# Value products by token, with one sum column a head, and the attention turned before its projection

**Profile.** One profiled execution on the slowest core, in us unless ns is written; L12 is line 12 of the kernel. 1 busy time (PEld: TensorE's weight loads), 2 busy tenths in 40 slices (PEclk: granted clock), 3 DMA queues, 4 the chain that ended last, 5 costly groups with the idle time before them and its releaser, 6 DMA issues.

```text
span 390.6 us, 11987 instructions; the slowest of 8 cores (384.0 to 390.6 us)
## 1 busy us (share of the span) xinstructions
PE 322.6 (83%) x4712; PEld 220.1 (56%) x4712; DVE 294.5 (75%) x683; ACT 205.3 (53%) x466; POOL 172.7 (44%) x416
## 2 busy tenths in 40 slices
PE   1298877977799999999999848979999897889974
PEld 1154443654478777665665524766676555556753
DVE  2204753888889999987899975998998988987831
ACT  1144333433299988244333311858888443368862
POOL 2310311274677767600122450664554346696341
PEclk9999998999999999999999987989999999999999
DMA  7453333245554465525545565402342445554000
GB/s 206 165 138 98 84 88 85 69 120 123 130 122 85 109 140 128 122 69 124 117 109 150 124 130 128 110 20 70 80 111 70 107 132 124 123 123 117 21 15 20
DMA packets 20935, 41.09 MB, mean 105 GB/s; under 512 B 2704, under 2 KB 12560, under 8 KB 20752
## 3 DMA queue, kind: packets, MB, share of 16 engines
q1 hardware_dynamic: 20016, 39.26, 41.1%
q10 hardware_dynamic: 864, 1.06, 1.0%
HBM read 35.07 MB, written 5.24 MB: 103 GB/s over the span
## 4 chain that ended last, share of the span: by engine, by line
PE 41%; DVE 23%; issue 10%; DMA 10%; POOL 9%; ACT 3%; DVEq 2%; SPq 1%; ACTq 1%; POOLq 0%
PE ps_scores L668 8%; PE ps_scores_t L801 7%; DVE row_max L979 6%; DMA k_dram<-k_ctx 5%; PE ps_sums L738 5%; DVE shifted L985 4%; PE ps_hidden L709 3%; PE ps_sums L743 3%; DVE recip L993 3%; DMA causal<-in_c_causal 3%; PE ps_wide L765 3%; PE ps_hidden L792 2%; PE ps_back L721 2%; POOL pre_rstd L474 2%; PE ps_wide L763 2%
## 5 line engine op out<-in xcount | busy, mean ns | idle before, releaser
L979 DVE TENSOR_REDUCE row_max<-ps_scores 128x8 f32<-128x512 f32 x112 | 76.4, 682 | 32.2 <-PE ps_scores L679 20.0
L633 ACT ACTIVATE probs<-ps_scores_t 128x512 f32<-128x512 f32 x112 | 64.6, 597 | 49.0 <-PE ps_scores_t L801 48.5
L985 DVE TENSOR_TENSOR shifted<-ps_scores,row_max 128x512 f32<-128x512 f32 x112 | 77.4, 691 | 3.9
L801 PEld LDWEIGHTS ps_scores_t<-ident,shifted 128*128 128x128 f32 x448 | 48.0, 141 | 50.5 <-issue 46.6
L801 PE MATMUL ps_scores_t<-ident,shifted 128*128 128x128 f32 x448 | 72.1, 284 | 1.7 <-DVE shifted L985 1.2
L668 PE MATMUL ps_scores<-k_slots,q_rows 64*64 64x512 f32 x448 | 63.5, 631 | 8.6 <-issue 3.1
L993 DVE RECIPROCAL recip<-ps_sums 128x128 f32<-128x128 f32 x56 | 52.6, 938 | 1.0 <-PE ps_sums L743 1.0
L738 PE MATMUL ps_sums<-probs,v_wide 128*32 128x64 f32 x1792 | 37.1, 223 | 14.4 <-issue 12.3
L471 POOL TENSOR_TENSOR pre_var_eps<-pre_mean_var,eps 128x1 f32<-128x1 f32 x32 | 6.1, 190 | 96.0 <-DVE pre_mean_var L900 96.0
L738 PEld LDWEIGHTS ps_sums<-probs,v_wide 128*32 128x32 f32 x1792 | 29.1, 110 | 24.6 <-issue 22.0
L524 POOL TENSOR_SCALAR v_wide<-v_ctx,parity 128x128 f32<-128x128 f32 x64 | 38.1, 607 | 0.1
(11 more groups left out here) (102 smaller groups left out, 535.9 us busy)
## 6 DMA issues: line engine op xcount, KB each, us to landing
k_slots<-k_dram SPq DMA_DIRECT2D x56, 512.0 KB, 4.8
k_dram<-k_ctx SPq DMA_DIRECT2D x32, 64.0 KB, 4.4
k_dram<-k_self SPq DMA_DIRECT2D x24, 64.0 KB, 1.8
w_mlp<-in_w_mlp SPq DMA_DIRECT2D x3, 512.0 KB, 6.4
k_dram<-zeros SPq DMA_DIRECT2D x2, 512.0 KB, 10.6
rows<-in_rows SPq DMA_DIRECT2D x1, 1024.0 KB, 8.3
w_qo<-in_w_qo SPq DMA_DIRECT2D x7, 128.0 KB, 4.7
w_ctx<-in_w_ctx ACTq DMA_DIRECT2D x1, 512.0 KB, 7.0
```

The lines of the kernel that those rows point to most:

```text
L633: nc.scalar.activation(probs[:, 4 * u:4 * u + 4, :], ps_scores_t[:, u, :] .rearrange("p (h t) -> p h t", t=P), ACT.Exp, scale=SCALE).then_ ...
L801: ins = nc.tensor.transpose(ps_scores_t[:, u, q * P:(q + 1) * P], shifted[:, n % 2, u, q * P:(q + 1) * P], ident[:, :])
L979: v.tensor_reduce(row_max[:, SLOTS * u:SLOTS * (u + 1)], ps_scores[:, u, :].rearrange("p (n k) -> p n k", k=LEN), AX_X, ALU.max).then_inc( ...
L985: v.tensor_tensor(shifted[:, n % 2, u, :].rearrange("p (n k) -> p n k", k=LEN), ps_scores[:, u, :].rearrange("p (n k) -> p n k", k=LEN), r ...
```

**Starting point.**

| what | value |
|---|---|
| the profiled execution's own time | 392.4 us |
| span of its slowest core | 390.6 us |
| spans of all cores | 384.0 to 390.6 us |
| TensorE matmul busy | 322.6 us, 83% |
| VectorE busy | 294.5 us, 75% |
| ScalarE busy | 205.3 us, 53% |
| GpSimd busy | 172.7 us, 44% |
| of that the spreading of context values | 38.1 us |
| chain that ended last | PE 41%, DVE 23%, issue 10%, DMA 10%, POOL 9% |

**Task.**

```python
h = _ln(x)
qkv = (h @ Wqkv + bqkv).reshape(Bx, Nx, 3, H, D)          # H = 16, D = 8
a = _sdpa(q, k, v).reshape(Bx, Nx, C)                     # softmax(q k^T / sqrt(D)) v
x = x + (a @ Wos + bos)
h = _ln(x)
q = (h @ Wq + bq).reshape(Bx, Nx, H, D)
kv = (context @ Wkv + bkv).reshape(Bx, Mx, 2, H, D)
a = _sdpa(q, k, v).reshape(Bx, Nx, C)
x = x + (a @ Woc + boc)
h = _ln(x)
x = x + (jax.nn.gelu(h @ W1 + b1, approximate=True) @ W2 + b2)
```

**Patch.** The roles in the value product are exchanged: 32 tokens of a pair of heads are the stationary operand, and the values with a column of ones a head (2 x 9 = 18 columns) move past them. There are 32 such products a unit, 4 column tiles for each of 8 pairs, in place of 16 with values and 8 with ones. The result has tokens on the partitions and 9 columns a head, the ninth the sum, so 16 reciprocals a token are enough; the multiplication reads them repeated over the 8 channels. The attention then has to be turned by a matmul with the identity and copied by ScalarE before its projection. The turn joins those of the phase, and the projection moves from ahead of the turns to behind the value products. The values of context and of self-attention are stored with zeros and ones already in place, so GpSimd's spreading goes; the tiles are cleared once at the start by VectorE, and each context value tile is copied by two instructions of 64 rows in place of one of 128.

```diff
-VALUES = -1
+VALUES = ATTN_TURN = -1
...
 def turns_of(j):
 
     return [(part, n) for part, n, there in (
-        (H_PART, j + TURN_IN, exists(j + TURN_IN)), (MLP_PART, j + MLP_TURN, has_mlp(j + MLP_TURN))) if there]
+        (H_PART, j + TURN_IN, exists(j + TURN_IN)), (MLP_PART, j + MLP_TURN, has_mlp(j + MLP_TURN)),
+        (ATTN_PART, j + ATTN_TURN, exists(j + ATTN_TURN))) if there]
...
-        v_ctx = sb("v_ctx", [P, STREAMS, len(CROSS), SEQS_OF_PAIR, DIM // 2])
-        v_wide = sb("v_wide", [P, RING, SEQS_OF_PAIR, HEADS // 2, GROUP])
-        ones_wide = sb("ones_wide", [P, 2, GROUP])
-        parity = sb("parity", [P, 2])
+        v_ctx = sb("v_ctx", [P, STREAMS, SEQS_OF_PAIR, len(CROSS), HEADS // 2, V_PAIR])
+        v_self = sb("v_self", [P, RING, SEQS_OF_PAIR, HEADS // 2, V_PAIR])
         k_slots = sb("k_slots", [P, RING, SLOTS, P])
         zeros = sb("zeros", [P, K_ROW])
         k_dram = nc.dram_tensor("k_dram", (DRAM_RING, (P + 1) * K_ROW), F32).ap()
         row_max = sb("row_max", [P, HEADS])
         shifted = sb("shifted", [P, 2, HALVES, 512])
         probs = sb("probs", [P, HEADS // 2, P])
-        recip = sb("recip", [P, P])
-        attn_t = sb("attn_t", [P, 2, P])
-        turned = sb("turned", [P, 2, 2, P])
+        recip = sb("recip", [P, HEADS])
+        attn = sb("attn", [P, DIM])
+        turned = sb("turned", [P, 2, 3, P])
...
+        def heads_of(wide, e):
+
+            rows = wide[64 * e:64 * e + 64]
+            return rows.rearrange("p (g x) -> p g x", x=V_PAIR)[:, :, V_HEAD * e:V_HEAD * e + HD]
+
+        def own_v(f):
+            return v_self[:, f, :, :, :].rearrange("p b j x -> p (b j x)")
+
+        def context_v(s):
+            return v_ctx[:, s, :, :, :, :].rearrange("p b n j x -> p (b n j x)")
+
+        def by_head(cols):
+            return cols.rearrange("p (g d) -> p g d", d=HD)
...
-                def spread_values(n):
-
-                    c, layer = n % RING, layer_of(n)
-                    if n == CROSS_FIRST:
-                        pool.wait_ge(wide_cleared, 1)
-                        pool.wait_ge(ones_ready, N_ONES)
-                    pool.wait_ge(pv_ready.sem, pv_ready.at(n - RING))
-                    pool.wait_ge(ctx_copied, ctx_taken(ctx_step(CTX_V, None, stream_of(n))))
-                    src = v_ctx[:, stream_of(n), CROSS[layer], :, :].rearrange("p b c -> p (b c)")
-                    for e in range(2):
-                        pool.tensor_scalar(v_heads(c, e), by_group(src), parity[:, e:e + 1], None, ALU.mult) \
-                            .then_inc(ctx_v_ready.sem, 1)
...
                         for e in range(2):
-                            ins = nc.scalar.copy(v_heads(c, e, slice(64 * e, 64 * e + 64)),
-                                                 by_group(ps_wide[64 * e:64 * e + 64, V_COLS]))
+                            ins = nc.scalar.copy(heads_of(own_v(c), e), by_head(ps_wide[64 * e:64 * e + 64, V_COLS]))
...
-                        ins = nc.scalar.copy(v_ctx[:, part, :, :, :].rearrange("p n b c -> p b n c"),
-                                             src.rearrange("p (b n c) -> p b n c", b=SEQS_OF_PAIR, c=DIM // 2))
+                        if part == 0:
+                            act.wait_ge(ones_ready, N_ONES)
+                        for e in range(2):
+                            ins = nc.scalar.copy(heads_of(context_v(part), e), by_head(src[64 * e:64 * e + 64]))
...
                 def project(n):
                     if stream_of(n) == 0:
                         pe.wait_ge(qo_loaded[layer_of(n)], 16)
-                    pe.wait_ge(attn_ready.sem, attn_ready.at(n))
+                    pe.wait_ge(attn_turned_copied.sem, attn_turned_copied.at(n))
                     if exists(n - 1):
                         pe.wait_ge(residual_done.sem, residual_done.at(n - 1))
-                    nc.tensor.matmul(ps_back[:, Y], attn_t[:, n % 2, :],
+                    nc.tensor.matmul(ps_back[:, Y], turned[:, (n - ATTN_TURN) % 2, ATTN_PART, :],
                                      w_qo[:, layer_of(n), O_W, :], start=True, stop=True).then_inc(y_ready.sem, 1)
...
                 def values(n):
-                    f = n % RING
-                    own_v = self_v_ready if layer_of(n) in SELF else ctx_v_ready
-                    if n == 0:
-                        pe.wait_ge(ones_ready, N_ONES)
-                    pe.wait_ge(own_v.sem, own_v.at(n))
+                    f, layer = n % RING, layer_of(n)
+                    if layer in SELF:
+                        pe.wait_ge(self_v_ready.sem, self_v_ready.at(n))
+                    else:
+                        pe.wait_ge(ctx_copied, ctx_taken(ctx_step(CTX_V, None, stream_of(n))))
                     pe.wait_ge(probs_ready.sem, probs_ready.at(n))
                     if exists(n - 1):
                         pe.wait_ge(attn_ready.sem, attn_ready.at(n - 1))
-                    for b in range(SEQS_OF_PAIR):
-                        for q in range(2):
-                            for g in range(GROUPS):
-                                nc.tensor.matmul(ps_sums[GROUP * g:GROUP * g + GROUP, 64 * b:64 * b + 64],
-                                                 v_wide[:, f, b, 2 * g + q, :],
-                                                 probs[:, 2 * g + q, 64 * b:64 * b + 64], start=q == 0, stop=q == 1)
-                    for q in range(2):
+                    for p in range(HEADS // 2):
                         for g in range(GROUPS):
-                            ins = nc.tensor.matmul(ps_sums[GROUP * g:GROUP * g + GROUP, SUMS], ones_wide[:, q, :],
-                                                   probs[:, 2 * g + q, :], start=q == 0, stop=q == 1)
+                            b = g // 2
+                            v = v_self[:, f, b, p, :] if layer in SELF else v_ctx[:, stream_of(n), b, CROSS[layer], p, :]
+                            ins = nc.tensor.matmul(ps_sums[GROUP * g:GROUP * g + GROUP, V_PAIR * p:V_PAIR * p + V_PAIR],
+                                                   probs[:, p, GROUP * g:GROUP * g + GROUP], v, start=True, stop=True)
                     ins.then_inc(pv_ready.sem, 1)
...
+                        elif part == ATTN_PART:
+                            ins.then_inc(attn_turned_copied.sem, 1)
...
+                        elif part == ATTN_PART:
+                            pe.wait_ge(attn_ready.sem, attn_ready.at(n))
+                            src = attn[:, :]
...
                     if has_mlp(j + MLP_OUT):
                         mlp_down(j + MLP_OUT)
-                    if exists(j + OUT):
-                        project(j + OUT)
                     if turns_of(j - 1):
                         turns(j - 1)
                     if exists(j + VALUES):
                         values(j + VALUES)
+                    if exists(j + OUT):
+                        project(j + OUT)
...
-                def value_sides():
-
-                    v.memset(v_wide[:, :, :, :, :], 0.0).then_inc(wide_cleared, 1)
-                    v.memset(ones_wide[:, :, :], 0.0).then_inc(ones_ready, 1)
-                    v.memset(parity[:, :], 0.0).then_inc(ones_ready, 1)
-                    dve.wait_ge(ones_ready, 2)
-                    for q in range(2):
-                        for e in range(2):
-                            at = (2 * q + e) * HD
-                            v.memset(ones_wide[64 * e:64 * e + 64, q, at:at + HD], 1.0).then_inc(ones_ready, 1)
+                def value_sides(tile, groups):
+
+                    v.memset(tile[:], 0.0).then_inc(sides_cleared, 1)
+                    dve.wait_ge(sides_cleared, 1 + (tile is v_ctx))
                     for e in range(2):
-                        v.memset(parity[64 * e:64 * e + 64, e:e + 1], 1.0).then_inc(ones_ready, 1)
+                        at = V_HEAD * e + HD
+                        v.memset(groups[64 * e:64 * e + 64, :, at:at + 1], 1.0).then_inc(ones_ready, 1)
...
                 def normalise(n):
 
                     dve.wait_ge(pv_ready.sem, pv_ready.at(n))
-                    v.reciprocal(recip[:, :], ps_sums[:, SUMS]).then_inc(recip_done.sem, 1)
+                    heads = ps_sums[:, PV].rearrange("p (h x) -> p h x", x=V_HEAD)
+                    v.reciprocal(recip[:, :].unsqueeze(2), heads[:, :, HD:HD + 1]).then_inc(recip_done.sem, 1)
                     dve.wait_ge(recip_done.sem, recip_done.at(n))
-                    v.tensor_tensor(attn_t[:, n % 2, :], ps_sums[:, PV], recip[:, :],
+                    v.tensor_tensor(attn[:, :].rearrange("p (h d) -> p h d", d=HD), heads[:, :, 0:HD],
+                                    recip[:, :].unsqueeze(2).to_broadcast([P, HEADS, HD]),
                                     ALU.mult).then_inc(attn_ready.sem, 1)
...
+                        value_sides(v_self, v_self.rearrange("p f b j x -> p (f b j) x"))
                     if j == PHASES[1]:
+                        value_sides(v_ctx, v_ctx.rearrange("p s b n j x -> p (s b n j) x"))
```

(21 more changed lines are left out.)

**Predicted.** The prediction took VectorE (reciprocals) and TensorE (value products and sums) to bound the kernel in turn. Its terms, -9 - 8 + 10 + 2 - 2 = -7 us, gave 386 us, range 374 to 399.

**Outcome.** Change in run time: +3.0%.

The changed kernel takes 404.55 us (median of four runs, 401.91 to 412.6), against 391.75 us for the kernel before on the same chip: a ratio of 1.0304, 95% interval 1.0256 to 1.0353, so 3% slower. The ratio compares fast runs alone (the run of 412.6 us was in the chip's slower state), so it isn't the quotient of the two medians. The forecast was 386 us, faster.

A forecast was written before the change was run, and what follows sets the result against it.

The forecast's parts named there:

- 10 us for the move: TensorE: the projection, placed behind the value products, costs 0.4 us in half of the phases, 10 us back.
- 9 us for the reciprocal: VectorE: reciprocals fall from 938 ns to 0.2 us; of the 12 us on the chain about 9 leave.
- 8 us for the products: TensorE: value products and sums fall from 1.02 to 0.75 us; of 31 us on the chain about 8 go.
- 2 us for GpSimd's spared work: GpSimd: losing its spreading was valued at a gain of 2 us.
- The start: Start of the kernel: each context value copy of 586 ns becomes two, costing some 2 us.
- The added turn: TensorE: the turn mostly falls into the freed gap, and the copy runs beside the value products; no separate size given.

**Why the prediction was wrong.**

**The main cause: the place of the projection.** The change moved the projection on TensorE from ahead of the turns and value products to behind them. With the projection put back, and the attention turned and copied earlier to serve it, the kernel took 392.91 us in place of 404.55 us, 10.3 of the 11.9 us that the change costs by its ratio; the kernel before with only this move made took 413.08 us, 21.6 us more. The prediction counted 10 us for the move, as 0.4 us of TensorE's own time in half of the phases. That was the step that failed: it priced the move by what TensorE does and didn't follow the projection's result. That its 10 us lie beside the measured 10.3 us is luck, as the mechanism is another and the same move costs the kernel before twice that. TensorE takes its work in order and the turns wait for norms; those norms come behind residuals on VectorE, and the residuals wait for the projection. Behind the turns, the projection closes a loop (residual 0.29 us, VectorE's statistics 1.3, GpSimd's norms 2.9, turn 0.44, products 0.67, projection 0.43, and short gaps between them) that holds a phase of the second layer at 6.5 us, where the loop before ran between VectorE and GpSimd alone in 6.26 us. With the projection late in the kernel before, the same loop takes 6.88 us.

**The gains in the sum.** The prediction took 9 us for the reciprocal, 8 us for the products and 2 us for GpSimd's spared work off the time, and added the move as a term of its own. This step failed as well: the terms don't add. With the late projection and the longer start both undone, the kernel was only 2.5 us faster than the kernel before, and not 19. With the projection late the rest of the change is worth some 16 us, an estimate by difference (21.6 for the move and 6.6 for the start, less the 11.9 of the whole change), but that is won back from time that the move itself had added, as in the second layer, where the loop fell from 6.88 to 6.53 us; for the other layers this reading is argued and not shown.

**The reciprocal.** It was to fall to about 0.2 us and give 9 us. It fell from 938 to 244 ns, VectorE's busy time fell by 26 us, and the reciprocals on the chain that ended last fell from 11.4 to 1.2 us. But in the second layer's chain there is no reciprocal, before or after, so there nothing could come back. The step that failed is the taking of shares of the old chain as gains in a kernel whose chain is another.

**The value products.** 0.75 us in place of 1.02 us was expected, and it is 0.67 us: direction and size held. With 18 moving columns in place of 64, products start closer together: 64 of them in 0.55 us, 9 ns apart, so the 15 ns between the starts of those before weren't set by issue. But in the second layer the saving lies within the new loop and was spent there; with the projection back ahead, that layer's chain repeats every 6.03 us through ScalarE (two table loads of 1.28 us, the GELU, the exponentials, a copy) and the products don't stand in it.

**The start.** It was put at 2 us and cost 6.6 us, of which 5.2 us lie ahead of the first scores: with the ones of the context tile set after the masks and the norms, and each context value tile copied by one instruction (half of the context's heads left zero) the changed kernel took 398.28 us. The term was mis-sized, and the clearing of the new tiles wasn't in it. Two copies of 64 rows take 1.25 us where one of 128 rows took 0.59 us, which makes ScalarE and not TensorE set the pace of the last six context value tiles; and clearing 9,216 elements a partition (7.74 us) with the ones behind it ends after the mask has landed.

**Not foreseen: stops within the products.** On the slowest core TensorE stopped 2.7 us between two products of one unit, with nothing in the code to wait for, and 3.6 us a core in all on the mean; the kernel before has no such stop. With half of the products left out they are down to 0.1 us. The queue that brings instructions moved 45 packets and 0.74 MB in place of 38 and 0.62 MB. The Trainium skill, "Runtime: NRT & Kernel Launch", section "Instruction fetch mechanics", says that each engine's instructions are refilled in blocks of 16 KiB, 256 of them, while it executes; 0.74 MB in 45 packets is that size. It also says that the fetch is hidden, since an engine issues one instruction in about 20 cycles. By that rule these stops shouldn't be, and the measurement decides: the products and their weight loads are 128 instructions in 0.55 us, half of a block. The traces show that the stops are late refills: all 26 stand at five places of the program, the same on every core and a multiple of 256 of TensorE's instructions apart (within one), and each ends 1.3 to 1.7 us after a 16,384-byte packet of that queue has come in. Why these blocks came late and others in time is open. The stops aren't what the place of the projection cost: with the projection put back they are 4.3 us a core, and the time is within 1.6 us of the kernel before.

**What held.** The added turn (0.11 us more in the loop) and copy are cheap. With place and start both repaired the kernel took 389.21 us, ratio 0.9935 (0.9899 to 0.9971) to the kernel before: the new form of the products, the short reciprocals and the spared spreading are together worth a little more than the turn, the copy and the stops cost, and less than the 7 us that the forecast's sum gave the whole change. That kernel leaves half of the context's heads zero; with only the projection put back and everything computed, the time is 392.91 us, ratio 1.0041 (1.0006 to 1.0077), no gain.

**Open.** TensorE's clock was granted at its lower level (1.2 in place of 2.4 GHz) for 19.4 us of a core's span on the mean, against 13.6 us before. It isn't what made the change slow: with the projection put back it was 21.5 us, and with half of the products 24.8 us, and both kernels are 10 to 11 us faster than the changed one. What the clock itself costs here no run takes apart. GpSimd's spared spreading, put at 2 us, wasn't run alone either.

**What to carry to other kernels.**

Before a consumer is moved later on an engine that works in order, follow its result all the way round: if something between the old and the new place waits, over other engines, for the result of the last round, the move closes a loop, and the whole way round becomes the period where no other chain takes longer. A loop shows in the chain of waits as the same sequence repeated at an even distance; look for the loop that the new order would make and add up its rows, rather than subtract from the shares of the old chain. And count the instructions and copies that a new layout asks for, in the start as well: here rows that were copied in two halves cost twice. And ask what bounds a phase once the loop is gone: here it was ScalarE, which the change didn't relieve.

**What the runs showed of the hardware.**

- A ScalarE copy's time goes by the elements in each partition and not by the partitions: 64x512 took 620 ns, 128x512 took 586 ns and 128x128 took 266 ns.
- Float32 products with 18 moving columns in four 32-column tiles start 9 ns apart, against 15 ns for 64 columns; each brings a weight load of its own.
- A long run of such small products can outrun what feeds TensorE: stops of 0.4 to 2.9 us opened within it (up to 3.5 us with the projection put back), at the same instructions on every core, 256 instructions or a multiple of that apart, with other lengths on each core. In the changed kernel each ended 1.3 to 1.7 us after a 16,384-byte packet of the instruction queue had come in.
- A VectorE memset of 9,216 float32 elements a partition took 7.74 us, 0.84 ns each. The Trainium skill, "VectorE: DVE Perf Modes", section "Zero memsets can be issued as uint32 (trn2)", has one cycle an element whatever the type; the 2,048 elements of before took 1.76 us, 0.86 ns each, so for float32, the only type here, the time does go by elements.
